# Waiting for the landed rows of one group before gathering the next

**Trace summary.** The page is one execution under the profiler, slowest core; times in us unless marked ns, Lnnn a source line. Parts: engine busy times, 40 slices in busy tenths (PEclk is TensorE's granted clock), DMA queues, the critical chain, the costliest instruction groups (busy, mean ns, idle before and its releaser), DMA issues. The chain is left out here.

```text
span 14832.1 us, 191958 instructions
## 1 busy us (share of the span) xinstructions
PE 9282.0 (63%) x51661; PEld 7529.4 (51%) x51661; DVE 8154.6 (55%) x30197; ACT 5221.1 (35%) x14885; POOL 7824.5 (53%) x7887
## 2 busy tenths in 40 slices
PE   7885666677765656555534545799955555455554
PEld 5675666566655655444424444677743333333333
DVE  7665555544455555444442222699966655555556
ACT  3453333222223333222221111466634444344443
POOL 2335555565545555555545665488834444344443
PEclk7676666555556666555556666899975555555555
DMA  1121111244431111356633333233223333333332
GB/s 14 8 34 38 39 40 39 65 107 105 105 86 39 39 39 39 99 161 163 163 107 105 110 109 99 77 88 88 88 75 91 90 91 90 88 88 87 88 90 81
DMA packets 612550, 1206.43 MB, mean 81 GB/s; under 512 B 185426, under 2 KB 298544, under 8 KB 610992
## 3 DMA queue, kind: packets, MB, share of 16 engines
q0 software_dynamic: 282368, 575.57, 17.3%
q1 hardware_dynamic: 288768, 523.78, 10.9%
q10 hardware_dynamic: 40368, 94.82, 1.7%
HBM read 958.79 MB, written 234.74 MB: 80 GB/s over the span
## 5 line engine op out<-in xcount | busy, mean ns | idle before, releaser
L585 POOL DMA_INDIRECT WK<-tab,IDX x4640 | 4513.9, 973 | 3481.6 <-issue 1329.8
L1411 POOL DMA_INDIRECT B<-tab,IDX x1856 | 1770.7, 954 | 2033.5 <-ACT B L1541 1222.6
L1430 DVE TENSOR_REDUCE WK<-PS 128x4 f32<-128x1024 f32 x928 | 1131.6, 1221 | 1202.6 <-remote 1085.8
L1556 PE MATMUL PS<-B 27*128 27x512 bf16 x1856 | 779.7, 535 | 1333.9 <-DVE WK L1430 905.8
L837 PE MATMUL PS<-WK,B 128*128 128x2 f32 x3712 | 719.0, 298 | 1186.1 <-DVE WK L788 709.4
L837 PEld LDWEIGHTS PS<-WK,B 128*128 128x128 f32 x3712 | 760.0, 285 | 1263.5 <-DVE WK L788 747.0
L893 DVE TENSOR_TENSOR ACC<-ACC,PS 128x129 f32 x928 | 269.5, 290 | 1873.0 <-remote 1009.2
L906 PE MATMUL PS<-WK 128*128 128x129 f32 x5568 | 1182.2, 378 | 78.4 <-issue 67.5
L1541 ACT ACTIVATE B<-B 128x33 f32<-128x33 f32 x5568 | 1211.2, 308 | 8.0
L906 PEld LDWEIGHTS PS<-WK 128*128 128x128 f32 x5568 | 1026.8, 275 | 234.2 <-issue 212.7
L1589 PE MATMUL PS<-B,H 128*128 128x132 f32 x3712 | 886.6, 433 | 364.1 <-DVE ACC L1443 324.9
(11 more groups left out here) (426 smaller groups left out, 21976.2 us busy)
## 6 DMA issues: line engine op xcount, KB each, us to landing
H<-onehots SPq DMA_DIRECT2D x232, 768.0 KB
B<-onehots SPq DMA_DIRECT2D x232, 384.0 KB
onehots<-B ACTq DMA_DIRECT2D x232, 384.0 KB
WK<-onehots SPq DMA_DIRECT2D x232, 384.0 KB
WK<-tab,IDX POOLq DMA_INDIRECT x4640
onehots<-WK SPq DMA_DIRECT2D x232, 256.0 KB
onehots<-B SPq DMA_DIRECT2D x232, 128.0 KB
B<-tab,IDX POOLq DMA_INDIRECT x1856
```

The costliest lines, as they stand in the source:

```text
L585: po.indirect_dma_start(out=G[:, g % n, k, :], out_offset=None, in_=table, in_offset=bass.IndirectOffsetOnAxis(ap=IDX[:, idx, t:t + 1], ax ...
L1411: po.indirect_dma_start(out=eG[:, g % 4, k, :], out_offset=None, in_=tab[TW3], in_offset=bass.IndirectOffsetOnAxis(ap=IDX[:, o, t:t + 1], ...
L1430: ve.tensor_reduce(eM2[:, g, b:b + 2, 2 * i:2 * i + 2, 1] if isinstance(g, int) else eM2[:, bass.ds(g, 1), b:b + 2, 2 * i:2 * i + 2, 1].re ...
L1556: mm = pe.matmul(PS[:, b + h, :], eSEL[:, b + h, :], eET[:, r, 512 * i:512 * i + 512], start=True, stop=True)
```

**Old kernel.**

| | PE | DVE | ACT | POOL |
|---|---|---|---|---|
| busy us | 9282.0 | 8154.6 | 5221.1 | 7824.5 |
| share of the span | 63% | 55% | 35% | 53% |

**Task.**

```python
# layer 0, twice (l = 0, 1)
a = xt[row] @ att[:H] + et[col] @ att[H:]
a = leaky_relu(a, 0.2)
alpha = softmax of a over edges with the same col
m1 = (Binv[col] * stoich * alpha)[:, None] * xt[row]
eout = segment_sum(m1, col)            # pass a
m2 = (Dinv[row] * stoich * alpha)[:, None] * eout[col]
nout = segment_sum(m2, row)            # pass b for l = 0, pass f for l = 1
# layer 1
h = relu(concat(x[row], x[col]) @ mW1 + mb1)
aggregated = segment_sum(h @ mW2 + mb2, col)   # pass c
```

**Change tried.** GpSimd gets one more wait in the passes a (both times), f and c: before it issues the gathers of group g it waits until all four gathers of group g-1 have landed. Passes b, d and e are left as they are. In pass f TensorE's sum of a group and spread of another run whole, one after the other, in place of halves; the sum goes through the common `sum_pe`. In pass c the spread's wait for `S.xb` goes (the sum ahead of it in the same order waits for a count of `S.xb` too).

```diff
+        def settled(po, p, g, ring):
+
+            n = RING[ORDER[p]]
+            if g >= 1:
+                po.wait_ge(s_ring[(g - 1) % n], landed(g - 1, (g - 1) % n, n, ring[(g - 1) % n]))
...
@@ a_po, and in the same way f_po and c_po
                 po.wait_ge(S.r, at.r + g - 7)
+                settled(po, p, g, ring)
                 rows_po(po, p, 0, tab[TW], aG, g)
...
@@ f_pe
-                s, n = turn(j, u, 4), turn(j, u, 1)
-                if s:
-                    g, r = s
-                    pe.wait_ge(S.r, at.r + g + 1)
-                    pe.wait_ge(S.xb, at.xb + g - 1)
-                    sums(g, r, 0)
-                if n:
-                    g, r = n
+                if f := turn(j, u, 4):
+                    sum_pe(pe, at, f[0], f[1] % 4, fSTo, bR, AGb, 2)
+                if f := turn(j, u, 1):
+                    g, r = f
                     v = blocks(pe, 1, g)
                     streamed(pe, p, g, r)
                     pe.wait_ge(S.p2, at.p2 + g - 1)
-                    spread(g, r, 0, v)
-                if s:
-                    sums(*s, 1).then_inc(S.ag, 1)
-                if n:
-                    spread(*n, 1, v).then_inc(S.sv, 1)
+                    for k in range(4):
+                        for i in range(3):
+                            mm = pe.matmul(PS[:, 2 + r % 2, k:k + 1], fSTt[:, r % 4, 128 * k:128 * k + 128],
+                                           BP[:, bass.ds(v[k // 2] * 3 + i, 1)], start=i == 0, stop=i == 2)
+                    mm.then_inc(S.sv, 1)
...
```

More of the change, by code:

```diff
@@ L1075, in f_pe @@
             at, ring = raised_before(p)
[L1077 to L1089, removed]
             def body(j, u):
```

**Effect.** The edit cost 5.0% of the run time.

The changed kernel takes 15596.27 us (median; 15560.96 to 15603.13) against 14852.69 us for the kernel before in the same runs: a ratio of 1.0496, 95% interval 1.0485 to 1.0508. It is slower by some 740 us. The profiled execution has a span of 15612.6 us against 14832.1.

The account below looks back on a forecast made before the run. GpSimd's gather issue plus a landing pause was to bound passes a, f and c. Pass a gains 310 us, f loses 20 and c 160, about -130 us in sum: 14710 us, range 14500 to 14930.

Parts of the forecast that it names:

- Who sets the pace: Passes a, f and c: GpSimd becomes the bound, four issues of 4.66 us plus a pause per group, if the stalls go.
- the consumers' stalls: Passes a, f and c: consumers stall in bursts while gathers stream unbroken; the change breaks the stream after each group.
- GpSimd's restart after the landing: Passes a, f and c: GpSimd needs 0.1 us to wake after the landing.
- The pause in pass a: Pass a: 1.57 us landing plus 0.1 us, so 6.35 us a group instead of 7.02, gaining 310 us over two runs.
- The landing under load: Passes f and c: steady landing 1.9 us, 6.65 us a group, costing f 20 us and c 160 us.
- landings as quick as 1.57 us: Faster case, quick landings everywhere: f gains 50 us, c loses 90, kernel takes 14570 us.
- The forecast's slower way: Landings stay at 2.93 us: f and c need 7.7 us a group, lose 265 and 400 us; about 15200 us.
- TensorE's order and its dropped wait: Undivided order in f and dropped wait in c: move nothing while GpSimd sets the pace.
- guess of a late instruction fetch: Consumers' stalls: unbroken gather streaming holds up an instruction fetch or signal behind it; not proven by the rows.

**Why the prediction was wrong.**

The measured time, 15596 us, lies outside the range of 14500 to 14930 us and on the other side: faster was forecast, at 14710 us.

**Main cause.** GpSimd drains its gathers after every group of four, and no other work of its own covers the drain. Four issues take 4.66 us, the landing 1.6 to 3.0 us and GpSimd's restart 0.7 us, so a group takes 7.0 us or more, where it had taken 6.6 us in pass f and 6.0 us in pass c. With the three waits taken out and all else kept, the time was 0.9936 of the kernel before; with the waits alone it was 1.0474; with both 1.0496. With the wait moved behind one further gather, so that one issue of 1.25 us overlaps the landing, it was 1.0023.

**Who sets the pace: right.** The prediction had GpSimd become the bound in a, f and c, with a period of four issues plus a pause, and the consumers' stalls disappear. In the changed kernel the first readers wait for the gathers in all 232 groups of each of these passes, and the stalls seen before in pass a are gone.

**GpSimd's restart after the landing: the step that failed most.** The prediction added 0.1 us to the landing for GpSimd to wake, a term for which it had no row. Measured, GpSimd's next gather starts 0.72 us after the first reader, on average, in each of the passes a, f and c. The 0.62 us more in each of 928 groups come to 575 us, about two thirds of the 870 us that lie between the forecast of 130 us gained and the 740 us lost.

**The pause in pass a: mis-sized by that term, and it took the whole gain.** The prediction put it at 1.57 us for the landing plus the 0.1 us, so 6.35 us a group and 310 us gained over two passes. The landing held (1.6 us on average), but the pause is 2.3 us and the period 7.0 us: the 7.0 us that the stalls had cost before. With the wait in pass a alone the time was 1.0001 of that before.

The Trainium skill, "DMA: Bandwidth & Descriptors", section "Anatomy of one DMA — SWDGE (gpsimd) path", gives such a DMA a fixed cost of about 2 us, mostly completion rather than setup. This trace agrees roughly: 2.5 us from the start of the last issue to the reader in pass a, of which 1.6 us come after the issue has ended.

**The landing under load: right for c by luck, too short for f.** The prediction took 1.9 us for f and c, halfway between an undisturbed landing and the 2.93 us measured at the start of f, without a row of the steady state. In c it took 1.92 us on average. In f it took 3.03 us, no less than at the start of the pass, and the 1.13 us more are 262 us over 232 groups. In all, 20 us were forecast to be lost in f and 160 us in c, and f lost 436 us and c 324 us. Halving was wrong for f, where the next one-hot load is issued 0.13 us after a group's last gather (the median of the pass): the load falls on just the landing that is waited for. In c it is issued 0.95 us ahead of it. With the one-hot loads cut to 16 of 768 columns f took 195 us less and c 86 us less, and with f's stores cut as well f took another 55 us less; f's landing fell from 3.03 to 2.19 and then to 1.96 us.

The Trainium skill, "DMA: Bandwidth & Descriptors", section "Queues, rings and completion order", has each DMA engine take turns between its queues packet by packet; that loads and stores lengthen the gathers' landing, by 0.84 us a group in f for the loads (195 / 232), is in keeping with it.

**Even a quiet landing loses in f and c.** A drained group needs 7.0 us, as c showed without its loads, while a group took 6.6 us in f and 6.0 us in c before. In c that alone makes 1631 - 1393 = 238 us of the 324. The prediction had the sign of it for c, but took landings as quick as 1.57 us to cost c no more than 90 us and to gain 50 us in f, since it left out the 0.6 us more that GpSimd needs to go on.

**The forecast's slower way** had landings of 2.93 us in f and c, which comes out at 15200 us. The losses it gave, 265 and 400 us, add up to 665 us against 760 measured, but that is close by luck: too long a landing for c (1.92 us was measured) made up in part for the restart left out. What kept its total so low was the 310 us still credited to pass a.

**TensorE's order and its dropped wait: wrong.** The undivided order in f and the wait dropped in c were to move nothing. Alone they made the kernel 0.6% faster. Beside the waits they cost 168 us in f (1970 against 1802 us) and saved 183 us in c (1717 against 1900 us), so that the total hardly shows it. Beside the waits they go with a shift of the one-hot loads against the gathers: from 1.96 to 0.13 us after the start of a group's last gather in f, where the pause grew from 3.0 to 3.7 us on average, and from 0.61 us after it to 0.95 us ahead of it in c, where the pause fell from 3.4 to 2.6 us. Within the kernel with the waits alone, f's pause was 3.80 us where the load started 0.3 to 0.8 us after the last gather, and 2.92 us where it started 1.5 to 2.5 us after. That makes the shift the likely cause; no run moved the load by itself. Where the 0.6% without the waits comes from stays open.

**What to carry to other kernels.**

Here a wait for a DMA ahead of the next issue on the same engine cost landing plus restart once per round, 2.3 to 3.7 us on average, although buffers were free. Price such a wait by the distance from the last issue to that engine's own next instruction, not to the first reader. Take the landing from a stretch with the traffic that will run beside it, at the phase at which it will run. Where stalls are to be broken by pauses, ask first whether the pause is shorter than the stall: here it had the same size in one pass and was longer in two.

**What the hardware showed beyond that.**

While GpSimd issued gathers without a break, the other engines stood still together every few groups. Before the change VectorE alone had 52 waits of over 3 us without a named releaser between 1300 and 2500 us, in some 170 groups of pass a. In one such stall in the second pass a VectorE stood for 5.95 us, TensorE for 8.24 us and ScalarE for 9.57 us, all ending at about 4999 us into the run, just after GpSimd's last issue of a streak had ended at 4998.31. Where GpSimd paused after each group, 2.3 us in a and longer in f and c, no wait without a named releaser was left in these passes. What holds the engines up stays open. The prediction's guess of a late instruction fetch isn't borne out: in 37 of these 52 waits no packet of the instruction queues ran, and in pass c VectorE stood for 5.05 us until 8310.81, while no such packet ran between 8298 and 8318 us.
